# A graph-attention and graph-convolution kernel: another order of the stages, h and W1 products between the attention halves, s2 broadcast through HBM

## What was changed

TensorE's step now begins with the transposes of the next tile; the attention halves follow, with one h product (t < 4) or one W1 product (t = 4 to 7) after each half, and then the accumulation. The exponential is written back into its score buffer, one step earlier than before; the buffer `prob` is gone, and the next score is built into a buffer once its transposes are done. Rounding of the first half of the transposed tile waits for the first attention half (`att_half_done`), that of the second half for the second. The split x has two buffers, and VectorE's part of its rest goes to GpSimd. The s2 row of batches 1 to 7 is stored to HBM and read back with a broadcast by SyncE; batch 0's still goes through TensorE and ScalarE, ahead of the loop. The second layer's output stages move to t = 5, 6, 7 and t = 0 of the batch after (the last batch keeps t = 4 to 7). The products of the last batch, and the number of matmuls in all else, stay.

```diff
@@ buffers
-SR = 2
+SR = 3
-        xs_hi = sb("xs_hi", [P, C, 2 * P], F32R)
-        xs_lo = sb("xs_lo", [P, C, 2 * P], F32R)
+        xs_hi = sb("xs_hi", [P, 2, C, 2 * P], F32R)
+        xs_lo = sb("xs_lo", [P, 2, C, 2 * P], F32R)
-        prob = sb("prob", [P, N])
...
@@ when the output stages run
+        def out_pair(b, t):
+            if b == B and t >= 4:
+                return b - 1, t - 4
+            if b < B and t >= 5 and batch_live(b - 1):
+                return b - 1, t - 5
+            if t == 0 and batch_live(b - 2):
+                return b - 2, PAIRS - 1
+            return None
...
@@ sync
+            def broadcast_s2(b):
+                sp.wait_ge(s_ready, (b + 1) * T)
+                sp.dma_start(s2_rows_d[b % 2].rearrange("m p -> p m"), s12[:, b % 2, :, 1],
+                             allow_slow_non_contiguous=True).then_inc(s2_stored, 16)
+                sp.wait_ge(s2_stored, b * 16)
+                sp.wait_ge(z_ready, b * T)
+                sp.dma_start(s2b[:, :], s2_rows_d[b % 2:b % 2 + 1].rearrange("o m p -> o (m p)").to_broadcast([P, N])
+                             ).then_inc(s2b_in, 16)
...
@@ scalar
+            def make_z(n):
+                m = n + 3
+                if m % T == 0:
+                    if m == 0:
+                        act.wait_ge(s2b_ready, 2)
+                    else:
+                        act.wait_ge(s2b_in, m // T * 16)
+                if m == 1:
+                    act.wait_ge(w_split, 3)
+                wait(act, pt_done, 2 * n + 4)
+                nc.scalar.activation(score[:, m % ZR, :], s2b[:, :], ACT.Identity,
+                                     bias=s12[:, m // T % 2, m % T, 0:1]).then_inc(z_ready, 1)
+            def exp_of(n):
+                k = (n + 2) % SR
+                act.wait_ge(negmax_done, n + 3)
+                nc.scalar.activation(score[:, n % ZR, :], score[:, n % ZR, :], ACT.Exp,
+                                     bias=neg_max[:, k:k + 1],
+                                     accum_out=row_sum[:, k:k + 1]).then_inc(exp_done, 1)
+            def round_pt(n, i):
+                act.wait_ge(pt_done, n * 2 + 3 + i)
+                wait(act, (att_half_done, att_done)[i], n + 1)
+                nc.scalar.activation(pt_hi[:, 4 * i:4 * i + 4, :], bank_pt[i][:, :].rearrange(
+                    "p (k q) -> p k q", k=4), ACT.Copy).then_inc(pt_rounded, 1)
...
@@ vector, a step's order
+                if live(b, t, -1):
+                    k = (n - 1) % SR
+                    dve.wait_ge(r_done, n)
+                    dve.bn_stats(stats[:, k, :], x1[:, slot(u, t, -1), :]).then_inc(stats_done, 1)
...
+                if live(b, t, 2):
+                    scale_prob(n)
...
+                if gt_step:
+                    rest_of_gt(b - 1, t - 2)
+                    if live(b, t, 1):
+                        rest_of_pt(n, 0)
+                if n != -2 and live(b, t, 3):
+                    leaky_of(n)
...
+                if n >= 0 and live(b, t, 1) and not gt_step:
+                    rest_of_pt(n, 0)
+                if makes_h(b, t):
+                    rest_of_h(b + 1, 1 - u, 2 * t, bank_mix)
...
+                if live(b, t, 3):
+                    mask_and_max(n)
+                if n >= 0 and live(b, t, 1):
+                    rest_of_pt(n, 1)
+                if live(b, t):
+                    elu_of(n)
+                if makes_h(b, t):
+                    rest_of_h(b + 1, 1 - u, 2 * t + 1, bank_pt[0])
+                    if t < 3:
+                        split_x(b + 1, t + 1)
...
@@ tensor
+            def transpose_prob(b, t):
+                n = b * T + t
+                pe.wait_ge(prob_ready, n + 2)
+                for i in range(2):
+                    wait(pe, pt_split, n * 2 + 1 + i)
+                    if i == 0 and t > 0 and makes_h(b, t - 1):
+                        pe.wait_ge(h_split, b * T + T + 2 * t)
+                    for j in range(4):
+                        k = 4 * i + j
+                        mm = pe.transpose(bank_pt[i][:, j * P:(j + 1) * P],
+                                          score[:, (n + 1) % ZR, k * P:(k + 1) * P], ident[:, :])
+                    mm.then_inc(pt_done, 1)
...
+            def filler(b, u, t, j):
+                if makes_h(b, t) and j == 0:
+                    pe.wait_ge(x_split, b * PAIRS + PAIRS + t + 1)
+                    if t == 0:
+                        wait(pe, r2_done, b * T - T)
+                    else:
+                        pe.wait_ge(h_split, b * T + T + 2 * t - 1)
+                    make_h(2 * t, [xs_hi[:, t % 2, :, :], xs_lo[:, t % 2, :, :]], bank_mix)
+                elif makes_h(b, t):
+                    pe.wait_ge(pt_split, (b * T + t) * 2 + 3)
+                    make_h(2 * t + 1, [xs_hi[:, t % 2, :, :], xs_lo[:, t % 2, :, :]], bank_pt[0])
+                elif batch_live(b - 1) and 4 <= t and b < B:
+                    q = t - 4
+                    if j == 0:
+                        if q % 2 == 0:
+                            pe.wait_ge(gt_split, b * 4 - 2 + q)
+                        if q == 0 and batch_live(b + 1):
+                            pe.wait_ge(h_split, b * T + T + 7)
+                        else:
+                            wait(pe, r2_done, b * T - T + 2 * q)
+                    times_w1(q, j, bank_mix)
...
             def step(b, half, u, t):
                 n = b * T + t
+                if live(b, t, 1) and n != 0:
+                    transpose_prob(b, t)
                 if live(b, t):
                     if t == 0:
                         pe.wait_ge(h_split, b * T + T)
                     wait(pe, elu_done, n)
-                    pe.wait_ge(pt_split, n * 2 + 1)
-                    attend(u, 0)
...
-                if batch_live(b + 1) and t == 5:
...
-                    s2_rows(b + 1, 1 - u, 0)
+                    attend(n, u, 0).then_inc(att_half_done, 1)
+                if n == 0:
+                    transpose_prob(b, t)
+                filler(b, u, t, 0)
                 if live(b, t):
-                    pe.wait_ge(pt_split, n * 2 + 2)
-                    attend(u, 1).then_inc(att_done, 1)
-                if batch_live(b + 1) and t == 5:
-                    pe.wait_ge(s2b_ready, b * 2 + 3)
-                    s2_rows(b + 1, 1 - u, 1)
+                    attend(n, u, 1).then_inc(att_done, 1)
+                filler(b, u, t, 1)
```

More of the change, by code:

```diff
@@ L107, in build @@
         o_var_eps, o_rstd, o_mean_rstd, o_shift = rings(sb("o_per_row", [P, 4, 4]))
-        stats = sb("stats", [P, SR, 6])
-        mv = sb("mv", [P, SR, 2])
+        moments = sb("moments", [P, 8 * SR + 16])
+        stats, mv, o_stats, o_mv = (moments[:, i:i + r * w].rearrange("p (r w) -> p r w", r=r) for i, r, w in (
+            (0, SR, 6), (6 * SR, SR, 2), (8 * SR, 2, 6), (8 * SR + 12, 2, 2)))
         x1 = sb("x1", [P, XS, D])
@@ L121, in build @@
         w1_raw = score[:, 1, 0:C * D].rearrange("p (c d) -> p c d", c=C)
-        products = prob[:, :].rearrange("p (v d) -> p v d", v=2 * C)
+        products = score[:, 0, :].rearrange("p (v d) -> p v d", v=2 * C)
         adjT_raw = [x1[:, T + 4 * k:T + 4 * k + 4, :].rearrange("p s d -> p (s d)") for k in range(2)]
@@ L185, in steps, with makes_h @@
                 step(g // T, g // T // 2, g // T % 2, g % T)
+        def makes_h(b, t):
+            return batch_live(b + 1) and b >= 0 and t < 4
         def x0_part(buffer, q):
@@ L197, in slot, with out_bank @@
             return (T * u + t + shift) % XS
-        def out_bank(b, q):
-            return [bank_mix, bank_att, *bank_pt][q if isinstance(b, int) and b == B else 0]
+        def out_bank(c, q):
+            return [bank_mix, bank_att, *bank_pt][q if c == B - 1 else 0]
+        def out_pair(b, t):
[6 more added lines that the diff above has]
+            return None
         def last_pair(b, q):
-            return isinstance(b, int) and b * PAIRS + q == B * PAIRS - 1
+            return b * PAIRS + q == B * PAIRS - 1
         def adjT_step(b, t):
@@ L223, in load_xT @@
                 m = b * PAIRS + q
-                if isinstance(b, int) and b == 0:
+                if b == 0:
                     wait(sp, x_split, m - 1)
@@ new lines, in store_out, with reload_x @@
+            def store_out(c, q):
+                s = slot(c % 2, 2 * q)
+                sp.wait_ge(result_ready, c * PAIRS + q + 3)
+                if last_pair(c, q):
+                    sp.wait_ge(last_result_ready, 1)
+                sp.dma_start(out[c * PAIRS + q], x1[:, s:s + 2, :]).then_inc(out_done[s // 2], 16)
+            def reload_x(b, q):
+                if 2 <= b < B:
+                    sp.wait_ge(out_done[slot(b % 2, 2 * q) // 2], b // 2 * 16)
+                    load_x(b, b % 2, q)
@@ new lines, in round_ @@
+            def round_(b):
+                if batch_live(b + 1):
+                    load_xT(b + 1, 2)
+                reload_x(b, 3)
+                if batch_live(b + 1):
```

(163 more changed lines are left out.)

210 lines of the change are left out of this document (60 added, 150 removed).

## The computation

```python
# layer 0, for each of the 8 batches
h  = x @ W                                   # (1024, 256)
s1, s2 = h @ a1, h @ a2                      # (1024,) each
e  = leaky_relu(s1[:, None] + s2[None, :], 0.2) * adj
x  = layernorm(x + elu(softmax(e, axis=1) @ h + beta * h))
# layer 1
deg = adj.sum(1); dis = where(deg > 0, rsqrt(deg), 0)
norm_adj = adj * dis[:, None] * dis[None, :]
x  = layernorm(x + norm_adj @ (x @ weight) + bias)
```

## Where the time went without the edit

| | before |
|---|---|
| median of 3 runs | 547.76 us (546.09 to 549.42) |
| the profiled execution's own time, its span | 547.5 us, 545.4 us |
| PE, PEld busy | 486.6 us (89%), 444.2 us (81%) |
| DVE, ACT, POOL busy | 467.0 us (86%), 415.1 us (76%), 444.2 us (81%) |

### Profiler output for the unedited kernel

The page is one execution under the profiler, slowest core; times in us unless marked ns, Lnnn a source line. Parts: engine busy times, 40 slices in busy tenths (PEclk is TensorE's granted clock), DMA queues, the critical chain, the costliest instruction groups (busy, mean ns, idle before and its releaser), DMA issues. The chain is left out here.

```text
span 545.4 us, 10466 instructions
## 1 busy us (share of the span) xinstructions
PE 486.6 (89%) x3416; PEld 444.2 (81%) x3416; DVE 467.0 (86%) x1138; ACT 415.1 (76%) x771; POOL 444.2 (81%) x752
## 2 busy tenths in 40 slices
PE   3387698999999999999999999999999999889974
PEld 3276686898998899898989899889989899779954
DVE  4989987989889988989899988989898988998725
ACT  2548667788787978788887888787987878897642
POOL 0158999798899979997999889997989889978863
PEclk9758999999999999999999999999999999999988
DMA  6931220111013101310014100310103001200102
GB/s 226 385 123 65 78 78 19 61 40 39 22 40 118 38 20 40 128 46 23 20 39 137 30 31 22 135 40 20 41 36 121 1 20 40 98 2 19 40 22 77
DMA packets 16904, 35.18 MB, mean 64 GB/s; under 512 B 2000, under 2 KB 2128, under 8 KB 16848
## 3 DMA queue, kind: packets, MB, share of 16 engines
q1 hardware_dynamic: 16848, 34.48, 18.4%
HBM read 26.08 MB, written 8.39 MB: 63 GB/s over the span
## 5 line engine op out<-in xcount | busy, mean ns | idle before, releaser
L732 PE MATMUL bank_att<-h_hi,pt_hi 128*128 128x256 f32 x512 | 148.9, 291 | 9.8 <-DVE pt_lo L674 9.8
L732 PE MATMUL bank_att<-h_lo,pt_hi 128*128 128x256 f32 x512 | 145.5, 284 | 0.0
L732 PE MATMUL bank_att<-h_hi,pt_lo 128*128 128x256 f32 x512 | 145.4, 284 | 0.0
L732 PEld LDWEIGHTS bank_att<-h_hi,pt_hi 128*128 128x128 f32 x512 | 98.0, 191 | 20.4 <-issue 15.7
L732 PEld LDWEIGHTS bank_att<-h_lo,pt_hi 128*128 128x128 f32 x512 | 98.1, 192 | 0.1
L732 PEld LDWEIGHTS bank_att<-h_hi,pt_lo 128*128 128x128 f32 x512 | 98.0, 191 | 0.0
L760 PE MATMUL bank_acc<-adjT_hi,x1s_hi 128*128 128x512 f32 x256 | 78.8, 423 | 9.7 <-DVE gt_lo L558 6.0
L591 DVE SCALAR_TENSOR_TENSOR score<-score 128x1024 f32<-128x1024 f32 x64 | 85.5, 1336 | 1.8 <-ACT score L499 1.3
L674 DVE TENSOR_TENSOR pt_lo<-bank_pt,pt_hi 128x512 fp32r<-128x512 f32 x128 | 82.0, 680 | 1.3 <-ACT pt_hi L484 0.6
L847 PE MATMUL bank_pt<-ident,prob 128*128 128x128 f32 x512 | 68.6, 278 | 14.8 <-DVE prob L582 10.5
L474 ACT ACTIVATE elu<-bank_att,per_row 128x256 f32<-128x256 f32 x64 | 30.4, 475 | 67.0 <-PE bank_att L732 57.3
(11 more groups left out here) (118 smaller groups left out, 1186.3 us busy)
## 6 DMA issues: line engine op xcount, KB each, us to landing
xT_sb<-xT_d SPq DMA_DIRECT2D x32, 256.0 KB, 2.7
x<-x_d SPq DMA_DIRECT2D x32, 256.0 KB, 3.6
out_d<-x SPq DMA_DIRECT2D x32, 256.0 KB, 2.0
adj_sb<-adj_d SPq DMA_DIRECT2D x8, 512.0 KB, 8.0
x<-adjT_d SPq DMA_DIRECT2D x8, 512.0 KB, 3.6
s2b<-W_d SPq DMA_DIRECT2D x1, 256.0 KB, 2.9
s2b<-a_d SPq DMA_DIRECT2D x1, 256.0 KB, 5.0
score<-W_d SPq DMA_DIRECT2D x1, 256.0 KB, 6.1
```

The source lines that it names most:

```text
L732: mm = pe.matmul(bank, lhs[l](p), rhs[r](p), start=first and j == 0, stop=last and j == len(passes) - 1, skip_group_check=skip)
```

## On the chip

The kernel now needs 24.6% more time.

The kernel after takes 682.27 us (median of 4 runs, 680.77 to 682.97) against 547.03 us in the same comparison: a ratio of 1.246, 95% interval 1.2413 to 1.2508. It is slower by 135 us. The profiled execution took 682.18 us, its span is 680.0 us.

The account below looks back on a forecast made before the run. The prediction took TensorE to bound the steady stretch: 1.6 us a batch saved over some seven batches makes 11 us, and 547.8 - 11 is about 537 us, with ramp and tail unchanged; range 524 to 553 us.

Parts of the forecast that it names:

- TensorE bounds the steady stretch: Steady batches: TensorE busy 62 of 64 us at the full clock, a batch lasting about 60.0 us.
- the new order covers the waits for rounding: TensorE's step: second attention half, fillers and accumulation cover the rounding of the transposed tile; 1.6 us a batch gained.
- the strongest way to a slower kernel: s2 broadcast between scores of t = 4 and 5 stops ScalarE's score once a batch; about 555 us; slower: 0.21.
- the 512 KB broadcast at 8.0 us: s2 broadcast, if as slow as the adj loads: 8.0 us, longer than a step.
- 3.8 us of a batch that were not pure issue: TensorE's batch beyond 56.2 us of issue: s2 transposes 0.8 us, some 3 us waits for rounding, elu and splits.
- a bit under half: Share of TensorE's 3.8 us a batch credited to the change: 1.6 us, over some seven batches 11 us.
- no other wait takes its place: Steady batches: covering the rounding wait was counted as gain, 1.6 us a batch, with no new wait on TensorE subtracted.
- the busy sums of the engines: VectorE busy 58 and GpSimd 57 of 64 us; at 56.2 us a batch both would be nearly full.

## Looking back

### Why the prediction was wrong

The prediction was 537 us, a gain of 11 us, from the thought that TensorE bounds the steady stretch and that the new order covers the waits for rounding; the kernel took 682 us, 135 us more than before. Runs that undo parts of the change show where 90 of the 135 us come from: 47 us from the place of three pieces of work in the engines' queues, 43 us from the way of the s2 row through HBM. The other 45 us stay open.

**The main cause: the new order closes loops through the in-order queues within one step.** In the chain of waits of the kernel after, one turn through ScalarE and GpSimd (exponential, gt, `pt_hi`, next score, `x1s_hi`; then `x1s_lo`, the per-row chain, bias, `xs_lo`, negated maximum, and the next exponential) takes 10.41 us in a step with h and gt, against 7.03 us in which TensorE issues a step's matmuls. A batch of 8 steps went from 60.4 to 77.0 us while VectorE's and GpSimd's busy share fell from about 90% to between 64 and 70%. Three places in the queues (of ScalarE's `x1s_hi`, of VectorE's `xs_hi`, and of GpSimd's bias and `xs_lo` ahead of the negated maximum and the residual) account for 47 of the 135 us: with the s2 transfers left out, putting all three elsewhere took the kernel from 639.47 to 592.27 us. For `x1s_hi` the data were early enough: with `x1s_hi` alone put first, GpSimd's wait for it fell from 165 to 0.4 us. The Trainium skill's page "TensorE: Matmul & The Clock Gate", in the section on the array's architectural detail, calls the queues of ScalarE and VectorE strictly first in, first out; these traces agree, since one other place in ScalarE's order took the 165 us away.

**The loops stand side by side.** The move of `x1s_hi` alone gave 27.0 us, that of `xs_hi` alone 4.6 us, both together 50.7 us; GpSimd's order alone gave 31.6 us. A loop that is cut uncovers another of nearly its length. So the largest wait in the list (165 us) was worth 27 us when it was taken away alone.

**The second cause: the s2 row's way through HBM, 43 us.** Without the two transfers the kernel took 639.47 us, and the whole gain lies in the seven steps in which a new s2 row is first used: 11.1 against 7.0 us in the steady batch looked at, 21.2 against 8.1 us in the first. (With `x1s_hi` and `xs_hi` moved it was worth 32 us.) The prediction had named this trip as the strongest way to a slower kernel, but put its whole case at 555 us, and on the wrong transfer: it feared the 512 KB broadcast at 8.0 us, which landed in 4.1 us (the median of seven); the store of 4 KB ahead of it took 8.3 to 10.7 us and had no term in the sum.

**What stays open: 45 us.** With the three orders changed and no trip the kernel still takes 592 against 547 us, in a steady batch all of it in the four steps that follow t = 0 to t = 3, those with h (37.6 against 29.7 us; the other four are together 2.2 us shorter than before). The six batches between the first and the last make up 31 of the 45 us, the start and the end the rest. Giving the second h product another bank changed nothing (592.46 us). In these steps VectorE's whole queue, about 7.4 us of work, runs in series with the residual on GpSimd: in the kernel before both halves of `pt_lo` stood between the elu and the moments that wait for the residual, now only a part of h does. In that same run a turn through TensorE, from one step's transposes to the next's, is just as long (8.68 us). The longest of these steps, 10.8 us against 7.2, is the one behind t = 0, where the change put an output stage of the second layer beside the h products. In the run with the three orders changed and no trip the chain of waits passes there through that stage, on GpSimd (`o_per_row`) and on ScalarE (`x`), for 3.6 us before it gets to `x1s_hi`:

```profile
317.48 1.15 POOL o_per_row L387
...
320.49 0.59 ACT x L447
321.07 0.40 ACT x1s_hi L510
```

No run put that output stage back, so what it is worth is not shown. That the score's build, mask and exponential now follow one another within one step, for want of the third buffer that `prob` was, fits the traces too, but it was only argued: no run gave that buffer back, and how the 45 us divide is not settled.

**Which step failed.** The prediction gave TensorE 3.8 us of a batch that were not pure issue, and let the change win "a bit under half" of them by covering the wait for the rounding of the transposed tile. That this wait can be covered was right for the attention: its wait for the tile fell from 9.8 to 3.1 us over the run. The step that failed was the next one, that no other wait takes its place. Even on TensorE one did, for the second h product now waits 41.1 us for the rest of that tile; and a steady batch grew by 16.6 us, where 1.6 us of gain were forecast. The prediction took the busy sums of the engines (58 and 57 of 64 us) as the only bound of the other queues. A sum bounds an engine that is never made to wait; what bounded this kernel was the order. The diff had it: `x1s_hi` behind the exponential, the next score and `pt_hi`, the elu near the end of VectorE's step with the moments that wait for its residual at the head of the next, `xs_hi` last on VectorE and `xs_lo` ahead of the negated maximum on GpSimd. Adding up the turn through ScalarE and GpSimd with the mean durations of the trace before gives 9.6 us for a step with h and gt, an estimate (4.4 us on ScalarE: exponential 1.14, gt 1.07, `pt_hi` 0.59, score 1.14, `x1s_hi` 0.50; 5.1 us on GpSimd: `x1s_lo` 0.83, the per-row chain 2.09, bias 0.74, `xs_lo` 1.27, the negated maximum 0.19).

### What to carry to other kernels

Where several in-order engines are each 85 to 90% busy, follow every dependence that leaves an engine's step and comes back to its next step, and add up all that stands in the queues on the way, waiting or not: the step can be no shorter than the longest such turn, whatever the busy sums say. Of a long wait in the profile ask which loop it belongs to and whether a second loop of the same length runs beside it; only cutting both shows what either was worth. A transfer that sits between the last user of a buffer and its next needs a price for each leg, and the leg with the fewest bytes can be the dear one.

### What the runs showed of the hardware

The store of s2, 4 KB in single elements of 4 bytes, took 8.3 to 10.7 us in seven trips from its issue to the issue of the broadcast that waited for it, and 256 KB loads of x landed in 2.8 us. The kernel after moved 25,191 packets, the one without the trip 16,903; packets under 512 B went from 2,000 to 9,392, which is 1,056 for each of the 7 stores. The Trainium skill's page "DMA: Bandwidth & Descriptors", under Specifications, asks for at least 512 B in a transfer for the full rate; the trace agrees, with 0.4 GB/s (4 KB in 10.3 us). No run stored the same row in larger pieces, so how much of the time the small pieces cost is not shown.

TensorE's granted clock was 0.97 and 0.96 of its full 2.4 GHz in the two stretches, where the kernel before had 1.00; TensorE was busy 50 to 52 of 64 us there instead of 62. Not all of the loss can come from it: with the three orders changed and no s2 trip it stood at 1.00 in two stretches of 66 us, and a batch still took 66.1 us.
